# The sorted part of a graph layer as one pipeline stage per segment and iteration

### Which function is being tuned?

```python
h = jnp.maximum(_layernorm(x, axis=-1), 0.0)
x = x + L0(h, edge_index, W1, b1, W2, b2, Wg, bg)      # the layer that the change touches
h = jnp.maximum(_layernorm(x, axis=-1), 0.0)
x = x + L1(h, coeff, W, h_bias, loop_weight, src, dst, edge_type_32)

def L0(node_emb, edge_index, W1, b1, W2, b2, Wg, bg):
    src, dst = edge_index
    pair = concatenate([node_emb[src], node_emb[dst]], -1)
    hid = relu(pair @ W1 + b1)
    inter = hid @ W2 + b2
    gated = inter * sigmoid(inter @ Wg + bg)
    summed = segment_sum(gated, src, N)
    counts = segment_sum(ones, src, N)
    return summed / maximum(counts, 1)[:, None]
```

### Which lines change?

The loop of the sorted part runs 72 + 5 iterations. In iteration c every engine does at most one stage of each segment: VectorE centres segment c, and the steps are those of segment c - 5. VectorE and TensorE do the steps first in the iteration. In each step VectorE makes the hots of the next step (that of the next segment behind a segment's last), and then waits for this step's matmuls and adds its own sums, not those of the step before. Row sums and subtraction, and reciprocal and normalising, become separate pieces. The pieces ahead of the loop go, since the loop's first iterations leave out what is not yet there.

```diff
+        DEPTH = 5
         def over_sorted(eng, body):
-            over(eng, body, RS, 2, 2, 4)
+            over(eng, body, RS + DEPTH, 2, 6, 7)
...
+        def valid(m):
+            return not isinstance(m, int) or 0 <= m < RS
...
 # ScalarE
-            def sorted0(j, b, i):
-                n = j + FS
-                if more(j, 1):
-                    gates(n + 1)
-                if more(j, 2):
-                    copy_turned(n + 2)
-                if more(j, 3):
-                    squares(n + 3, 1 - b)
-                if more(j, 1):
-                    parts(j + 1, 1 - b)
-                if more(j, 3):
-                    deviation(n + 3, 1 - b)
-                if more(j, 1):
-                    middle(j + 1, 1 - b)
-                if more(j, 2):
-                    hidden(n + 2)
...
+            def sorted0(c, b, i):
+                n = c + FS
+                if valid(c - 4):
+                    gates(n - 4)
+                if valid(c - 1):
+                    deviation(n - 1, 1 - b)
+                if valid(c - 4):
+                    parts(c - 4, b)
+                if valid(c - 3):
+                    hidden(n - 3)
+                if valid(c - 4):
+                    middle(c - 4, b)
+                if valid(c - 2):
+                    copy_turned(n - 2)
+                if valid(c):
+                    squares(n, b)
...
 # TensorE
-            pe.sem_inc(step_added, 1)
-
-            mm(p_sum[:, 512:512 + R * W], zero16[:, 0:P], zero16[:, :], start=True, stop=True).then_inc(hot_used, 1)
-
-            def sorted0(j, b, i):
-                n = j + FS
-                groups = groups_of(mybir.EngineType.PE, j)
-                if more(j, 1):
-                    outputs(n + 1)
-                if more(j, 2):
-                    turn0(n + 2, b, 0)
-                pe.wait_ge(parts_ready, j + 1)
-                pe.sem_inc(step_begun, 1)
-                steps(j, b, groups)
-                if more(j, 2):
-                    hidden(n + 2)
...
+            pe.sem_inc(step_added, 2)
+
+            def sorted0(c, b, i):
+                n = c + FS
+                if valid(c - DEPTH):
+                    groups = groups_of(mybir.EngineType.PE, c - DEPTH)
+                    pe.wait_ge(parts_ready, c - DEPTH + 1)
+                    pe.sem_inc(step_begun, 1)
+                    steps(c - DEPTH, 1 - b, groups)
+                if valid(c - 3):
+                    outputs(n - 3)
+                if valid(c - 2):
+                    hidden(n - 2)
+                if valid(c - 1):
+                    turn0(n - 1, 1 - b, 0)
...
 # VectorE
+            def segment_hots(half, g, first):
+                for u in range(TG):
+                    m = v.tensor_scalar(hot[:, ds(half, 1), u * GN:(u + 1) * GN].rearrange("p k n -> p (k n)"), iota512[:, :],
+                                        group_base[:, ds(g, 1)], srt_node[:, ds(first + u, 1)], ALU.add, ALU.is_equal)
+                m.then_inc(hot_ready, 1)
+
             def steps(j, groups):
...
-                    for u in range(TG):
-                        m = v.tensor_scalar(hot[:, ds(half, 1), u * GN:(u + 1) * GN].rearrange("p k n -> p (k n)"), iota512[:, :],
-                                            group_base[:, ds(g, 1)], srt_node[:, ds(j * TG + u, 1)],
-                                            ALU.add, ALU.is_equal)
-                    m.then_inc(hot_ready, 1)
-
-                    before = dve.snap((g - ((g - low + 127) >> 7)).with_bounds(min_val=0, max_val=NG - 1))
-                    dve.wait_ge(step_added, k)
+
+                    within_j = dve.snap(((high - g + 127) >> 7).with_bounds(min_val=0, max_val=1))
+                    segment_hots(other, (g + within_j).with_bounds(min_val=0, max_val=NG - 1),
+                                 (j * TG + TG - within_j * TG).with_bounds(min_val=0, max_val=RT))
+                    dve.wait_ge(step_added, k + 1)
                     dve.wait_ge(hot_used, k)
-                    add_step(other, before)
+                    add_step(half, g)
...
-            def sorted0(j, b, i):
-                n = j + FS
-                groups = groups_of(mybir.EngineType.DVE, j)
-                if more(j, 3):
-                    centre(n + 3, 1 - b, i + b + 1 + FS // 2)
-                steps(j, groups)
-                if more(j, 1):
-                    message(n + 1, msum[:, :, :])
-                if more(j, 3):
-                    variance(n + 3, 1 - b)
-                if more(j, 1):
-                    rest(j + 1, 1 - b)
-                if more(j, 3):
-                    normed(n + 3, 1 - b)
-                if more(j, 1):
-                    last_part(j + 1, 1 - b)
...
+            def sorted0(c, b, i):
+                n, j = c + FS, c - DEPTH
+                if isinstance(c, int) and j == 0:
+                    dve.wait_ge(table_loaded, 4 * 16)
+                    segment_hots(0, 0, 0)
+                if valid(j):
+                    steps(j, groups_of(mybir.EngineType.DVE, j))
+                if valid(c - 1):
+                    variance(n - 1, 1 - b)
+                if valid(c):
+                    row_sums(b, i + FS // 2)
+                if valid(c - 4):
+                    message(n - 4, msum[:, :, :])
+                if valid(c):
+                    subtract_mean(n, b)
+                if valid(c - 1):
+                    inverse(n - 1, 1 - b)
+                    normed(n - 1, 1 - b)
+                if valid(c - 4):
+                    rest(c - 4, b)
+                    last_part(c - 4, b)
```

More of the change, by code:

```diff
@@ L120, in gnn_kernel @@
         place_hi = sb("place_hi", [P, RT])
-        srt_node = sb("sorted_source", [P, RT])
+        srt_node = sb("sorted_source", [P, RT + TG])
         srt_idx = sb("sorted_gather_rows", [P, 2, RT], I32)
@@ L360, in steps_of @@
             return (low0, low1), (count0, count1), (first, first + count0), (before, low0 + count0 - 1)
+        DEPTH = 5
         def over_sorted(eng, body):
-            over(eng, body, RS, 2, 2, 4)
-        def more(j, ahead):
-            return not isinstance(j, int) or 0 <= j + ahead < RS
+            over(eng, body, RS + DEPTH, 2, 6, 7)
+        def valid(m):
+            return not isinstance(m, int) or 0 <= m < RS
         def act_both(q):
@@ L819, in steps @@
                 with pe.Fori(groups[0], groups[1] + 1) as g:
-                    k = pe.snap(j + 1 + g)
+                    k = pe.snap(j + g + 1)
                     half = pe.snap(((k + 1) & 1).with_bounds(min_val=0, max_val=1))
@@ L1134, in step_table, with row_sums @@
                 v.tensor_copy(tab[:, :, 5:6], first.rearrange("o (s u) -> o s u", u=2)[:, :, 0:1]).then_inc(table_ready, 1)
-            def centre(s, b, i):
+            def row_sums(b, i):
                 dve.wait_ge(gathered[b], 2 * 16 * TG * (i + 1))
@@ L1139, in centre, with subtract_mean @@
                 v.tensor_reduce(est[b][:, 0, :], r, AX.X, ALU.add).then_inc(edge_summed, 1)
+            def subtract_mean(s, b):
+                r = rows[b][:, :, :, :].rearrange("p u e f -> p (u e) f")
                 dve.wait_ge(edge_summed, s + 1)
@@ L1143, in centre @@
                     scalar=-1.0 / D, in1=r, op0=ALU.mult, op1=ALU.add).then_inc(edge_centred, 1)
+            def centre(s, b, i):
+                row_sums(b, i)
+                subtract_mean(s, b)
             def variance(s, b):
@@ L1147, in variance, with inverse, normed @@
                 v.tensor_reduce(est[b][:, 1, :], esq[:, :, :], AX.X, ALU.add).then_inc(edge_var, 1)
-            def normed(s, b):
+            def inverse(s, b):
                 dve.wait_ge(edge_dev, s + 1)
                 v.reciprocal(est[b][:, 3, :], est[b][:, 2, :]).then_inc(edge_inv, 1)
+            def normed(s, b):
                 wait(dve, rows_turned, s - 1)
@@ L1236, in sorted_edges @@
                     if k == 0:
-                        done(v.tensor_copy(srt_node[:, :], pos[:, :]))
-                done(v.tensor_copy(tmp_i[0][0:1, :], srt_node[0:1, :]))
+                        done(v.tensor_copy(srt_node[:, 0:RT], pos[:, :]))
+                done(v.tensor_copy(tmp_i[0][0:1, :], srt_node[0:1, 0:RT]))
+                done(v.memset(srt_node[:, RT:RT + TG], -1.0))
                 done(v.tensor_scalar(tmp_i[1][0:1, :], tmp_i[0][0:1, :], 9, None, ALU.arith_shift_right))
@@ L1256, in _ @@
             variance(0, 0)
+            inverse(0, 0)
             normed(0, 0)
@@ L1272, in _ @@
                 if s + 1 < FS:
+                    inverse(s + 1, 1 - b)
                     normed(s + 1, 1 - b)
@@ L1280, in add_step @@
                                 ALU.add).then_inc(step_added, 1)
+            def segment_hots(half, g, first):
[3 more added lines that the diff above has]
+                m.then_inc(hot_ready, 1)
             def steps(j, groups):
-                low = groups[0]
-                with dve.Fori(low, groups[1] + 1) as g:
-                    k = dve.snap(j + 1 + g)
```

(37 more changed lines are left out.)

### Where does the old version spend its time?

The page is one execution under the profiler, slowest core; times in us unless marked ns, Lnnn a source line. Parts: engine busy times, 40 slices in busy tenths (PEclk is TensorE's granted clock), DMA queues, the critical chain, the costliest instruction groups (busy, mean ns, idle before and its releaser), DMA issues.

```text
span 3026.3 us, 73554 instructions
## 1 busy us (share of the span) xinstructions
PE 2236.4 (74%) x22783; PEld 1727.3 (57%) x22784; DVE 1762.5 (58%) x4164; ACT 1010.6 (33%) x1973; POOL 1381.3 (46%) x1341
## 2 busy tenths in 40 slices
PE   4666555553677777777776998989898888888880
PEld 2333333332565666666664556777777777777770
DVE  6655555553666666666666774555555555555554
ACT  1221355552445454445453443222222211211110
POOL 5755455645766666666642334433333332332210
PEclk9667566565778777888777666999988988888885
DMA  5211122115211111111103552111111111111119
GB/s 209 31 22 24 24 27 27 27 19 153 60 22 21 23 23 21 23 23 21 23 16 117 171 170 80 36 35 35 33 30 28 30 27 28 27 27 26 26 28 319
DMA packets 150427, 159.61 MB, mean 53 GB/s; under 512 B 41322, under 2 KB 117242, under 8 KB 150362
## 3 DMA queue, kind: packets, MB, share of 16 engines
q1 hardware_dynamic: 82584, 90.92, 9.7%
q0 software_dynamic: 52608, 42.08, 9.1%
q10 hardware_dynamic: 15170, 25.85, 2.2%
HBM read 103.83 MB, written 54.91 MB: 52 GB/s over the span
## 4 chain that ended last, share of the span: by engine, by line
PE 50%; issue 14%; DVE 13%; DVEq 7%; ACT 7%; DMA 4%; POOL 3%; SPq 1%; ACTq 0%; POOLq 0%
PE p_out L901 12%; PE p_sum L924 10%; PE p_sum L831 8%; PE coefficients L770 7%; PE coefficients L892 3%; ACT weighted L625 3%; PE coefficients L759 2%; DVEq L1279 2%; POOL segment_nodes L544 2%; DVE edge_stats L1139 1%; DVEq L1357 1%; DVE weighted L1289 1%; PE p_out L765 1%; DVE weighted L1177 1%; DVE node_table L1279 1%
## 5 line engine op out<-in xcount | busy, mean ns | idle before, releaser
L556 POOL DMA_INDIRECT rows<-h_rows,gather_rows x392 | 370.0, 944 | 697.4 <-PE p_tr L885 591.9
L535 POOL DMA_INDIRECT rows<-in_x,sorted_gather_rows x576 | 554.4, 962 | 288.4 <-issue 160.3
L831 PE MATMUL p_sum<-msg_hi,weighted 128*128 128x65 bf16 x2704 | 410.4, 222 | 161.8 <-DVE node_table L1279 113.7
L924 PE MATMUL p_sum<-msg_hi,same 128*128 128x64 bf16 x2344 | 363.5, 212 | 121.7 <-issue 82.9
L831 PE MATMUL p_sum<-msg_mid,weighted 128*128 128x64 bf16 x2704 | 410.4, 221 | 0.0
L831 PE MATMUL p_sum<-msg_lo,weighted 128*128 128x64 bf16 x2704 | 409.6, 217 | 0.0
L831 PEld LDWEIGHTS p_sum<-msg_hi,weighted 128*128 x2704 | 298.0, 110 | 194.2 <-issue 189.7
L901 PEld LDWEIGHTS p_out<-wpair,weighted 128*128 128x128 f32 x3136 | 393.7, 204 | 18.6 <-issue 6.1
L901 PE MATMUL p_out<-wpair,weighted 128*128 128x64 f32 x3136 | 388.3, 286 | 0.6 <-ACT msg_lo L704 0.6
L1351 DVE TENSOR_TENSOR weighted<-coefficients,hT 128x2048 f32<-128x2048 f32 x98 | 224.6, 2292 | 250.3 <-PE coefficients L892 250.3
L924 PE MATMUL p_sum<-msg_mid,same 128*128 128x64 bf16 x2344 | 361.7, 207 | 0.0
(11 more groups left out here) (187 smaller groups left out, 4067.1 us busy)
## 6 DMA issues: line engine op xcount, KB each, us to landing
segment_types<-in_edge_type SPq DMA_DIRECT2D x97, 192.0 KB, 2.9
message_sums<-weighted ACTq DMA_DIRECT2D x13, 980.0 KB, 15.3
x_rows<-weighted SPq DMA_DIRECT2D x48, 256.0 KB
h_rows<-hb SPq DMA_DIRECT2D x48, 256.0 KB
weighted<-x_rows SPq DMA_DIRECT2D x48, 256.0 KB
out<-weighted ACTq DMA_DIRECT2D x48, 256.0 KB
rows<-in_x,sorted_gather_rows POOLq DMA_INDIRECT x576
segment_nodes<-in_src SPq DMA_DIRECT2D x26, 256.0 KB, 3.3
```

Of the source, the lines that this page charges most:

```text
L535: pool.indirect_dma_start(out=rows[b][:, u, e, :], out_offset=None, in_=x[:, :], in_offset=bass.IndirectOffsetOnAxis(ap=srt_idx[:, e, j * ...
L556: pool.indirect_dma_start(out=rows1[b][:, u, :], out_offset=None, in_=h1_dram[:, :], in_offset=bass.IndirectOffsetOnAxis(ap=gidx[:, 0, t:t ...
L831: m = mm(step_sum[:, ds(half, 1), r, 0:w].rearrange("p k w -> p (k w)"), hot[:, ds(half, 1), at:at + P].rearrange("p k n -> p (k n)"), par ...
L924: m = mm(step1[:, ds(half, 1), r, :].rearrange("p k w -> p (k w)"), hot1[:, ds(half, 1), at:at + P].rearrange("p k n -> p (k n)"), part[b] ...
```

### How long did it take before?

| | before |
|---|---|
| median of 3 runs | 3021.84 us (3021.1 to 3045.42) |
| the profiled execution's own time | 3028.1 us |
| span of its profile | 3026.3 us |
| mean granted TensorE clock, share of full speed | 0.778 |
| PE busy | 2236.4 us (74%) |
| DVE busy | 1762.5 us (58%) |
| ACT busy | 1010.6 us (33%) |
| POOL busy | 1381.3 us (46%) |
| first and last matmul of the sorted steps (line 831) | 769.7 and 1614.8 us |
| TensorE waiting for VectorE's add before a step, 775 to 1610 us | 110.8 us, 65 times |
| VectorE waiting for TensorE's step before an add, 775 to 1610 us | 171.8 us, 86 times |

### What happened to the run time?

Change in run time: +5.7%.

The changed kernel takes 3198.61 us (median of 4 runs, 3193.39 to 3200.52) against 3021.47 us for the kernel before, a ratio of 1.0568 with a 95% interval of 1.0509 to 1.0626. It is slower by 177 us.

The account below looks back on a forecast made before the run. The prediction took no engine as full and a ring of waits as the bound in the sorted part. 13.0 us a segment against 11.7 adds about 90 us, the deeper pipeline about 10 us: 3120 us, range 3060 to 3165 us.

Parts of the forecast that it names:

- the ring of waits: Sorted part, one iteration: last step, VectorE's tail, ScalarE's middle part and copy, TensorE's hidden layer and turn, next steps.
- the sum: Sorted part: 8.7 us work, 4.05 us idle, 0.2 us registers and semaphores: 13.0 us a segment against 11.7.
- That the hots and centring come out from in front of a segment's first step: VectorE, sorted part: the change takes hots and centring, about 3.3 us, from in front of the next step.
- The wait in TensorE: Between two segments' steps: VectorE 4.2 us and ScalarE 1.1 us, 1.25 us filled by outputs, leave 4.05 us idle.
- its last link: End of TensorE's wait: ScalarE's copy of the turned rows, after its middle part, ahead of TensorE's hidden layer and turn.
- The step that failed: TensorE, sorted part: its work a segment stays at 8.7 us after the change.
- these handovers: Sorted part: 0.2 us a segment for registers and semaphores, beside TensorE's 4.05 us of idling.
- The start: Ahead of the first step: five gathers of about 10 us instead of three, mostly hidden, cost about 10 us more.
- The way to a faster kernel, 2955 us,: Sorted part: if the copy doesn't hold TensorE, 10.8 us a segment, near 2955 us; faster by over 1%: chance 0.09.

### Why was the prediction wrong, though its direction held?

The prediction said slower, 3120 us with a range of 3060 to 3165 us; the kernel took 3198.61 us. The direction held, and so did the claim that VectorE's wait for a segment's last step makes TensorE idle; one link of the ring of waits and one term of the sum were wrong, and the size was off by 78 us.

**The main cause of the measured outcome** is that VectorE finishes a segment's last step before it starts the small operations for the other segments. In the kernel before it added the sums of the previous step, so those operations (its tail) started 0.34 us after the last step's first matmul, in the mean of 70 segments, and ran under it. In the changed kernel both the next segment's hots and the wait for the step's own sums stand ahead of them, and they start 3.09 us after it. TensorE then sits idle for 3.5 us a segment until the message, and behind it the hidden activations, are there. From the start of a segment's last step to the start of the next segment's first step it takes 10.40 us instead of 7.61, 70 times. With the step's body alone put back, in the new order of stages and with the pipeline of five, the kernel took 3020.18 us, no different from before. With only the add put back to the previous step's sums, the tail started 2.02 us after the last step's start and the kernel took 3125.19 us. Undone in this order, the wait for the own sums is worth 73 us of the loss, and the next hots ahead of the tail the remaining 105 us. The other order, the own sums with the hots of the same step, was not run, so the split holds for this order alone.

**That the hots and centring come out from in front of a segment's first step: right.** TensorE idled 1.49 us there before and 0.00 us in the changed kernel, in the mean of 70. The prediction gave the two operations 3.3 us; its own rows have 2.8 us (1217.95 to 1220.76), since the 3.3 us count the low part too. This number does not enter its sum. It did not foresee that the steps within a segment would follow each other faster, 2.90 us from start to start instead of 3.16, 25 us in all.

**The wait in TensorE: right in size, in part by luck, and wrong in its last link.** The prediction gave 4.05 us of idle time a segment, in one wait between two segments' steps, and 0.2 us for handovers; all idle time was 4.17 us (1016 less 715.80 us, by 72). It had named the copy of the turned rows as what releases TensorE last. In fact the outputs, which were to fill part of the wait, themselves wait for the hidden activations, 219.7 us over 63 segments or 3.5 us each, and the wait for the copy is 4.4 us in all, since slow outputs cover it. Most of the rest is idle time ahead of steps (43.3 us over 63 segments, 0.7 us each).

**The step that failed: TensorE's own work was held at 8.7 us a segment.** It measured 9.94 us (8.65 us before): 1.24 us by 72 segments is 89 us, which more than covers the miss of 78 us. The work is the same, but behind 3.5 us of idling the granted clock is 0.50 (1.2 GHz), and one matmul of the hidden layer takes 1088 ns instead of 661, one of the outputs 408 instead of 303, one of the turn 432 instead of 287. The Trainium skill, "TensorE: Matmul & The Clock Gate", section "What's actually happening", says that the throttled state is the default and activity releases it; the trace agrees, with 0.99 at the end of a segment's steps, 0.50 behind the wait, and with the wait filled by matmuls a mean granted clock of 0.97 from 800 to 1600 us, where the changed kernel has 0.75.

**Yet mending the low clock by itself gives little back.** With twelve matmuls that nothing reads put into the wait, outputs, hidden layer and turn took 1.16, 1.07 and 0.66 us instead of 2.08, 1.97 and 1.08, 2.2 us less in one segment and 1.8 us in the mean, and the kernel still took 3173.52 us. The time came back as a wait for the copy (0.60 us), as idle time ahead of the first step (0.75 us in that segment, 0.38 us in the mean), and as 3.25 us instead of 2.90 between the steps of a segment. So the second thing that the sum lacked is these handovers: it allowed 0.2 us for them, and the kernel with its clock up lies above 3120 us and above the range just the same.

**The start: right.** The deeper pipeline, with five gathers ahead of the first step instead of three, was put at about 10 us; the first step's matmul came 7.9 us later.

**The way to a faster kernel, 2955 us,** had as its condition that the copy does not hold TensorE. It hardly did, and the kernel was slower all the same. Even with ScalarE's hidden activations and copy put ahead of its deviation, and TensorE's hidden layer ahead of the outputs, it took 3100.69 us: TensorE then waits for VectorE's tail directly, for the message (78.7 us in 62 segments) and for the low part ahead of a segment's first step (57.9 us in 42 of them).

### What carries over to other kernels?

When two engines share a loop through a double buffer, the consumer's lag of one piece can be what lets its other work run under the producer's last piece; here it was. Before moving an add to its own step, or work for the next iteration ahead of the tail, note on the timeline when the tail starts against the producer's last piece; here 1.9 us of delay made 1.8 us of period, and 1.1 us more made 1.2 us. And a new idle stretch on TensorE has to be priced with the work behind it at the lower clock, while the handovers that this work hides have to be kept in the sum.

### What did the runs show of the hardware that was not expected?

At full clock the 48 matmuls of a step span about 2.3 us from the first start to the last end, but the next step of the same segment starts only some 3.2 us after the first. The means of the 98 pairs without outputs between them, and how long TensorE idled ahead of a segment's first step, are these (from the starts in the traces):

| kernel | pairs | granted clock in them | from the segment's first step to its second | from its second to its third | idle ahead of its first step |
|---|---|---|---|---|---|
| before | 3.16 us | 0.67 | 3.12 us | 3.21 us | 1.49 us |
| old body, new order | 3.18 us | 0.91 | 3.15 us | 3.18 us | 0.90 us |
| lagged add, hots ahead | 2.90 us | 0.78 | 2.75 us | 3.22 us | 0.02 us |
| the change | 2.90 us | 0.77 | 2.72 us | 3.26 us | 0.00 us |
| the change, wait filled | 3.25 us | 0.96 | 3.20 us | 3.27 us | 0.38 us |
| the change, hidden layer and activations early | 3.26 us | 0.60 | 3.19 us | 3.32 us | 1.40 us |

So the shorter pairs are the first ones of a segment, and only in the two kernels in which TensorE enters the first step without idling. They do not go with the clock: the kernel with the lowest one has the longest pairs. The records put most of the time before a second step down to issue (0.90 us with the old body in the new order). What TensorE does in it was not isolated; that its sequencer runs ahead while earlier matmuls keep the array busy is only an argument.

The second thing is that the clock fell without long idling. In the kernel with the hidden layer and activations early, TensorE was never idle for longer than 1.6 us between 800 and 1600 us, and still the granted clock fell to 0.50 in 63 separate stretches. In the kernel before, the longest idle stretch there was 2.2 us, with 57 such stretches. With the wait filled it was 1.1 us, with 13.
